# A two-layer decoder kernel: another order of calls in the attentions, zero regions cleared elsewhere, and dummy products ahead of transposes

**Trace summary.** One profiled execution on the slowest core, in us unless ns is written; L12 is line 12 of the kernel. 1 busy time (PEld: TensorE's weight loads), 2 busy tenths in 40 slices (PEclk: granted clock), 3 DMA queues, 4 the chain that ended last, 5 costly groups with the idle time before them and its releaser, 6 DMA issues.

```text
span 175.3 us, 3374 instructions; the slowest of 8 cores (171.6 to 175.3 us)
## 1 busy us (share of the span) xinstructions
PE 163.8 (93%) x1144; PEld 144.1 (82%) x1144; DVE 118.1 (67%) x354; ACT 91.7 (52%) x236; POOL 85.2 (49%) x115
## 2 busy tenths in 40 slices
PE   7999999999998999989999997999996999999564
PEld 7987898885786899769998996999993877899353
DVE  4437551747779854544996799999988288558262
ACT  2105682826788986337346564887333387310710
POOL 3206400794258699311874878699507022024322
PEclk9999978996999999999999999999999999999999
DMA  4999999999400057000000000000000000000001
GB/s 139 201 297 315 326 320 344 304 348 297 163 10 2 0 202 297 0 0 0 4 0 2 0 4 0 0 0 4 2 0 0 4 0 0 0 6 0 0 0 62
DMA packets 4241, 16.01 MB, mean 91 GB/s; under 512 B 1120, under 2 KB 1536, under 8 KB 3200
## 3 DMA queue, kind: packets, MB, share of 16 engines
q1 hardware_dynamic: 3936, 15.72, 27.9%
q10 hardware_dynamic: 288, 0.07, 0.2%
HBM read 15.53 MB, written 0.26 MB: 90 GB/s over the span
## 4 chain that ended last, share of the span: by engine, by line
PE 80%; DVE 8%; ACT 4%; issue 4%; POOL 3%; DVEq 0%; ACTq 0%; POOLq 0%
PE PS L904 19%; PE PS L1210 15%; PE PS L1085 6%; PE PS L911 6%; PE PS L1048 4%; PE PS L973 4%; PE PS L1238 4%; PE PS L1067 3%; PE PS L1225 3%; PE PS L964 2%; PE PS L1350 2%; DVE on_chip_X L1760 2%; PE PS L1317 2%; POOL on_chip_halves L483 1%; PE PS L918 1%
## 5 line engine op out<-in xcount | busy, mean ns | idle before, releaser
L1210 PE MATMUL PS<-on_chip_halves 128*128 128x256 f32 x258 | 35.3, 287 | 0.0
L1210 PEld LDWEIGHTS PS<-on_chip_halves 128*128 128x128 f32 x258 | 32.7, 192 | 0.6 <-issue 0.3
L483 POOL TENSOR_TENSOR on_chip_halves<-on_chip_e_gu,on_chip_halves 128x512 fp32r<-128x512 f32 x16 | 21.9, 1372 | 7.0 <-ACT on_chip_halves L675 6.7
L411 POOL TENSOR_TENSOR on_chip_ln_rs<-on_chip_ln_varsb,on_chip_mhalf 128x1 f32<-128x1 f32 x12 | 6.8, 566 | 28.1 <-DVE on_chip_ln_varsb L1442 28.0
L1760 DVE SCALAR_TENSOR_TENSOR on_chip_X<-PS,on_chip_comb_sb,on_chip_X 128x256 f32<-128x256 f32 x34 | 14.7, 475 | 0.5 <-PE PS L1225 0.2
L571 ACT ACTIVATE on_chip_xnT<-PS 128x256 f32<-128x256 f32 x12 | 4.5, 380 | 20.1 <-PE PS L918 19.7
L1238 PE MATMUL PS<-on_chip_halves 128*128 128x256 f32 x90 | 13.2, 284 | 1.2 <-POOL on_chip_halves L488 1.2
L775 ACT ACTIVATE on_chip_work<-PS 128x256 f32<-128x256 f32 (+1 forms) x22 | 8.3, 378 | 9.4 <-PE PS L1210 8.6
L1238 PEld LDWEIGHTS PS<-on_chip_halves 128*128 128x128 f32 x90 | 11.8, 192 | 1.4 <-POOL on_chip_halves L488 1.4
L1742 DVE TENSOR_TENSOR on_chip_work<-PS,on_chip_work 128x256 f32<-128x256 f32 (+1 forms) x22 | 9.2, 420 | 5.4 <-ACT on_chip_work L775 5.0
L488 POOL TENSOR_TENSOR on_chip_halves<-on_chip_e_dn,on_chip_halves 128x256 fp32r<-128x256 f32 x15 | 12.2, 812 | 0.5 <-ACT on_chip_halves L684 0.5
(11 more groups left out here) (204 smaller groups left out, 396.8 us busy)
## 6 DMA issues: line engine op xcount, KB each, us to landing
on_chip_e_gu<-e_gu SPq DMA_DIRECT2D x4, 1024.0 KB, 26.2
on_chip_e_dn<-e_dn SPq DMA_DIRECT2D x4, 512.0 KB, 28.6
on_chip_s_gu<-s_gu SPq DMA_DIRECT2D x1, 1408.0 KB, 17.8
on_chip_aw<-aw SPq DMA_DIRECT2D x2, 512.0 KB, 7.8
on_chip_xw<-xw SPq DMA_DIRECT2D x1, 1024.0 KB, 11.8
on_chip_mw<-mw SPq DMA_DIRECT2D x1, 1024.0 KB, 15.1
on_chip_late<-l_vg SPq DMA_DIRECT2D x1, 1024.0 KB, 6.7
on_chip_s_dn<-s_dn SPq DMA_DIRECT2D x1, 768.0 KB, 20.0
```

What stands on the lines that cost most here:

```text
L483: gp.tensor_tensor(half_of(wgu_low[b % NW], b), gate_up_of(b), half_of(wgu_high[b % NW].bitcast(F32), b), ALU.subtract).then_inc(S["w_low" ...
L1210: m = pe.matmul(ps, half_of(w[b % NW], b)[:, g, c, :], x[:, c, :, :].rearrange("p t k -> p (t k)"), start=(i == 0), stop=(i == len(steps) ...
```

**Old kernel.**

| what | value |
|---|---|
| time, median of 3 | 177.63 us (177.29 to 178.99) |
| the profiled execution's own time | 177.09 us |
| its span, slowest of 8 cores (core 7) | 175.3 us |
| spans of the eight cores | 171.6 to 175.3 us |
| mean granted TensorE clock, core 7 / cores 1 and 3 | 0.981 / 1.000 |
| TensorE busy (matmul) | 163.8 us, 93% of the span |
| VectorE, ScalarE, GpSimd busy | 118.1, 91.7, 85.2 us |
| chain that ended last: TensorE, VectorE, ScalarE, GpSimd | 80%, 8%, 4%, 3% |

**Reference program.**

```python
x = x + L0_attn(ln(x))        # causal softmax attention, 16 heads of 16, scores * rel_emb[distance]
x = x + L0_xattn(ln(x), ctx)  # 16 heads; keys and values at full, half and quarter length, summed, gated
x = x + L0_ffn(ln(x))         # shared silu expert of 704, and 16 experts of 128, the top 2 weighted
x = x + L1_attn(ln(x))        # gated linear attention, 4 heads
#   g = log_sigmoid(x @ Wgk1.T @ Wgk2.T + bgk2) / 32; bi = cumsum(g)
#   o_t = q_t^T S_t, S_t = diag(exp(g_t)) S_(t-1) + k_t v_t^T
#   (o * rsqrt(mean(o * o) + eps) * rms_w * silu(x @ Wg.T)) @ Wout.T
x = x + L1_xattn(ln(x), ctx)  # one head, softmax over the valid keys
x = x + L1_ffn(ln(x))         # ternary weights
```

**Patch.** Most of it puts calls of the engines' lists in another order, in the self attention, the cross attention, the linear attention and the last layer norm. The zeroed regions and some buffers of the linear attention lie elsewhere, so that GpSimd can clear them once the routing is done (`comb`), and the clearing stands ahead of the two layer norms' powers. `gap_warm` puts 5 and 4 products of 128x128, whose results nobody reads, ahead of the two sequences' transposes.

```diff
         g_t1 = slots(768, DC, P)
-        g_v = slots(1024, DV)
+        g_v = [part(base, DV) for base in (1024, 6144)]
         g_gate = slots(1536, DV)
-        g_at = slots(2048, 2, 2, P)
-        g_sq = slots(3072, H1, P)
-        g_gk = slots(3584, P)
-        g_ss = slots(3712, H1)
-        g_rr = slots(3720, H1)
-        g_qx = [part(8192 + t * 2048, DC, NCB, 2, CB) for t in range(T)]
+        g_at = [part(base, 2, 2, P) for base in (5120, 7168)]
+        g_sq = [part(base, H1, P) for base in (3072, 2048)]
+        g_gk = [part(base, P) for base in (3584, 2560)]
+        g_ss = [part(base, H1) for base in (3712, 2688)]
+        g_rr = [part(base, H1) for base in (3720, 2696)]
+        g_qx = [part(base, DC, NCB, 2, CB) for base in (7680, 8192)]
         g_kx = [part(8704 + t * 2048, KX) for t in range(T)]
...
             keys_by_head(1,1)
+            x_sum_low(1,1)
             x_shift_low(1,0)
-            x_sum_low(1,1)
             x_shift_low(1,1)
+            dn_low(0)
             x_sum_low(1,2)
...
             bias(L_X,0,"x_bo")
+            bias(L_X,1,"x_bo")
             x_sum_low(1,3)
-            dn_low(0)
             x_shift_low(1,3)
+            w_low(0)
+            ln(L_E,0)
+            ln(L_E,1)
             dn_low(1)
-            w_low(0)
+            dn_low(2)
             w_low(1)
             w_low(2)
-            bias(L_X,1,"x_bo")
-            dn_low(2)
-            ln(L_E,0)
-            ln(L_E,1)
             for b in range(NW, NB):
...
 
-                gp.wait_ge(S["x_done"], nth(L_E, 0))
-                gp.memset(part(4096 * t + 2048, 2 * 2 * P), 0.0).then_inc(S["atz"], 1)
-                gp.memset(part(8192 + 2048 * t, 512), 0.0).then_inc(S["atz"], 1)
+                gp.wait_ge(S["comb"], 2)
+                gp.memset(part((5120, 7168)[t], 2 * 2 * P), 0.0).then_inc(S["atz"], 1)
+                gp.memset(part((7680, 8192)[t], 512), 0.0).then_inc(S["atz"], 1)
 
...
 
+            g_zeros(0)
+            g_zeros(1)
             ln(L_G,0)
             ln(L_G,1)
-            g_zeros(0)
-            g_zeros(1)
             g_dk(1)
...
             bias(L_M,1,"m_bo")
+            ln(L_F,0)
+            ln(L_F,1)
             bias(L_F,0,"f_b")
             bias(L_F,1,"f_b")
-            ln(L_F,0)
-            ln(L_F,1)
 
...
             a_vals(0)
+            a_vals(1)
+            a_exp(0,0)
             a_queries(1)
-            a_exp(0,0)
-            a_vals(1)
-            x_sig()
+            a_pTs(0,0)
             a_exp(0,1)
-            a_pTs(0,0)
             a_exp(0,2)
...
             a_pTs(0,3)
+            x_sig()
             a_exp(1,0)
+            x_k()
+            a_ctxT(0)
             a_exp(1,1)
             a_exp(1,2)
-            a_ctxT(0)
-            x_k()
+            a_exp(1,3)
             a_pTs(1,0)
...
             a_pTs(1,2)
-            a_exp(1,3)
             copy_T(L_X,0)
...
             x_exp(0,1)
+            x_exp_low(0,1)
             x_pTs(0,0,0)
-            x_exp_low(0,1)
             x_pTs(0,0,1)
-            w_high(0)
             x_pTs(0,1,0)
...
             x_exp_low(0,2)
+            x_exp(0,3)
+            x_exp_low(0,3)
+            x_pTs(0,2,0)
             dn_high(0)
-            x_exp(0,3)
-            x_pTs(0,2,0)
-            x_exp_low(0,3)
+            x_exp(1,0)
             x_pTs(0,2,1)
-            x_exp(1,0)
             x_pTs(0,3,0)
+            x_pTs(0,3,1)
+            x_exp_low(1,0)
             x_exp(1,1)
-            x_exp_low(1,0)
-            x_pTs(0,3,1)
             x_exp_low(1,1)
-            dn_high(1)
+            w_high(0)
             x_pTs(1,0,0)
+            x_pTs(1,0,1)
             x_exp(1,2)
-            x_pTs(1,0,1)
-            w_high(1)
-            w_high(2)
             x_ctxT(0)
-            x_exp_low(1,2)
             x_pTs(1,1,0)
             x_pTs(1,1,1)
-            dn_high(2)
+            x_exp_low(1,2)
+            x_exp(1,3)
             x_pTs(1,2,0)
-            x_exp(1,3)
             x_exp_low(1,3)
...
             x_ctxT(1)
+            e_x_high(0)
+            w_high(1)
+            w_high(2)
             m_k()
-            e_x_high(0)
+            copy_T(L_E,0)
+            e_x_high(1)
+            dn_high(1)
+            dn_high(2)
+            copy_T(L_E,1)
             m_vals()
-            e_x_high(1)
-            copy_T(L_E,0)
-            copy_T(L_E,1)
 
...
             exp_ln_table()
+            m_keys()
             copy_T(L_G,0)
-            m_keys()
+            copy_T(L_G,1)
             g_gk1(0)
-            copy_T(L_G,1)
             g_gk1(1)
...
             g_abs(1)
+            g_eq(0)
             g_exp(1)
+            g_ek(0)
             g_ln(1)
-            g_ek(0)
             g_qks(0)
             g_qks(1)
-            g_eq(0)
+            g_ek(1)
             g_eq(1)
-            g_ek(1)
             g_values(0)
             g_silu(0)
+            g_values(1)
             g_silu(1)
-            g_values(1)
             g_squares(0)
...
             a_values(0)
+            a_values(1)
             a_q(1)
-            a_values(1)
             a_turn(0,0)
             a_scores(1)
+            a_turn(0,1)
             a_av(0,0)
-            a_turn(0,1)
             a_turn(0,2)
...
             a_turn(1,1)
+            x_v_low()
             a_turn(1,2)
-            x_v_low()
             ln_T(L_X,0)
             a_turn(1,3)
+            a_av(1,0)
             x_q(0)
-            a_av(1,0)
+            a_av(1,1)
             x_scores(0,0)
-            a_av(1,1)
             a_av(1,2)
...
             x_scores(1,0)
-            x_av(0,1,1)
             x_turn(0,2,0)
...
             x_scores(1,1)
+            x_av(0,1,1)
+            x_turn(0,3,0)
             x_av(0,2,0)
-            x_turn(0,3,0)
             x_turn(0,3,1)
...
             x_av(0,3,0)
+            x_av(0,3,1)
             x_turn(1,0,0)
-            x_av(0,3,1)
             x_turn(1,0,1)
...
             x_turn(1,1,0)
+            x_turn(1,1,1)
+            x_ctx_T(0)
             x_av(1,0,0)
-            x_ctx_T(0)
             x_av(1,0,1)
-            x_turn(1,1,1)
             x_out(0)
...
             x_ctx_T(1)
+            x_out(1)
             ln_T(L_E,0)
-            x_out(1)
             m_values()
...
 
+            def gap_warm(n):
+
+                pe.wait_ge(S["acc"], NE - 1)
+                keep_warm(n, 5)
+
+            m_fold()
             m_bias()
-            m_fold()
+            gap_warm(5)
             ln_T(L_G,0)
+            gap_warm(4)
             ln_T(L_G,1)
+            g_qks(0)
             g_gk1(0)
-            g_qks(0)
             g_gk1(1)
             g_z(0)
+            g_z(1)
+            g_gates(0)
+            g_gates(1)
             g_qks(1)
-            g_z(1)
             g_values(0)
-            g_gates(0)
             g_values(1)
-            g_gates(1)
             g_scores(0)
...
             a_lowest(1,1)
+            a_norm(0)
             a_lowest(1,2)
             a_lowest(1,3)
-            a_norm(0)
             x_values()
...
             ln_stats(L_X,1)
-            x_gate()
             ln_apply(L_X,1)
...
             x_max(1,0)
+            x_negate(1,0)
             x_max_low(1,0)
-            x_negate(1,0)
             x_max(1,1)
...
             x_max(1,2)
-            x_max_low(1,2)
             x_negate(1,2)
             x_norm(0,1)
+            x_max_low(1,2)
+            x_gate()
             x_max(1,3)
...
             x_norm(1,0)
+            x_norm(1,1)
             ln_stats(L_E,0)
-            x_norm(1,1)
             ln_apply(L_E,0)
...
             g_sums(0)
+            g_dq(0)
+            g_min(1)
             g_dk(0)
-            g_min(1)
             g_sums(1)
-            g_dq(0)
             g_dq(1)
...
             gated(0)
+            gated(1)
             mean_square(0)
-            gated(1)
             g_add(0,0)
...
             g_add(0,2)
```

**Predicted.** TensorE was taken to bound nearly the whole kernel, so only its idle waits could give time. Terms: 0.5 + 0.6 + 0.2 - 0.3 = 1.0, with smaller waits about 1.3 us, giving 176.3 us, range 174.7 to 177.9.

**Effect.** The kernel now needs 1.8% more time.

The changed kernel takes 180.65 us (median of 4, 180.52 to 180.71), the kernel before 178.31 us in the same set (177.63 us over its first three). The ratio is 1.0176, with a 95% interval of 1.0144 to 1.0208: slower by 1.8%, outside the range of 174.7 to 177.9 us.

The account below looks back on a forecast made before the run.

Parts of the forecast that it names:

- three small gains at waits of TensorE: Ahead of the score products 0.5 us, at the linear attention's start 0.6 us, in the tail 0.1 to 0.2 us.
- the wait at about 52 us: TensorE's 0.55 us idle ahead of the score products at 56.14 us; earlier exponentials were to give back 0.5 us.
- the clock: Granted clock, called unforecastable: core dips at 20 to 26 and 38 to 44 us, 1.1 and 1.5 us, might move.
- The wait at the start of the linear attention: Transposes at 134.12 us wait for a 1.04 us normalisation beside GpSimd's memsets; clearing regions earlier should remove 0.6 us.
- The dummy products: Ahead of the linear attention's transposes: fill idle time, give nothing, as the clock is already 1.00 at 134 to 138 us.
- weight splits that ScalarE does later: Before the transposes at 76.50 us: two splits ahead of the last copy may delay it some 0.3 us, charged.
- A late expert layer: Weight splits 10 us later delay the expert layer, GpSimd passes it on; 2 us lost would make 178.6 us.
- The end of the kernel: The tail, with GpSimd's root ahead of the bias, may give 0.1 to 0.2 us.

**Why the prediction was wrong.**

The prediction said 176.3 us, 1.3 us less than 177.6, from three small gains at waits of TensorE. The kernel came out 1.8% slower, at 180.65 us. Two steps failed: the wait at about 52 us, said to shrink by 0.5 us, grew by 0.7 us; and the clock, priced at nothing, cost the slowest core 3.4 us more than before. At full clock the kernel is 0.2 us longer (core 3, 171.6 and 171.8 us), where 1.3 us less was forecast.

**The main cause.** In the new order of the cross attention TensorE idles 1.26 us at about 52 us where it had idled 0.55 us, and behind that its granted clock was 0.63 from 52 to 66 us in four of eight cores, which costs such a core 5.1 us. The time is that of the slowest core, and in all four executions two or three cores had a mean clock of 0.962; of the 200 cores in the 25 timed executions of the kernel before none had a mean clock that low except those at about 0.82, and with the gap filled 3 of 88 had, where in the kernel is not on record. With only the attentions' order changed the kernel took 1.0187 of the time before (1.0131 to 1.0244); with only their order put back, 0.9902 (0.9846 to 0.9959). With two of ScalarE's calls swapped back the idle time was 0.55 us, and with ten products put into the gap it was none, and in neither did any core have that low stretch. Over both kernels with 1.26 us of idle time it came in 9 of 16 cores of the profiled executions, over the six others in 0 of 48; so chance, or a low clock that comes whatever the order, doesn't explain it. The Trainium skill, in "TensorE: Matmul & The Clock Gate", section "What's actually happening", says that the gate follows how busy TensorE has been recently; the runs agree: with the gap filled with useless products the clock from 52 to 66 us was 1.00 where it had been 0.63.

**Step by step.**

- The idle gap of TensorE at about 52 us (at 56 us in the slowest core of the kernel before) was to shrink from 0.55 us to almost nothing, since ScalarE's exponentials stand earlier: wrong in sign. The step looked at the exponentials alone and found them standing earlier in ScalarE's list. They could not start earlier: their bias comes from a negation on VectorE that ended at 51.10 us in core 3, at full clock, before and at 51.01 us after, whatever its place, as it lasts until GpSimd's product of 1.90 us is done. So the exponentials started at 51.05 in place of 51.13 us, and the copy behind them, which needed nothing but TensorE's turns, now waited for them too. The gap grew from 0.55 to 1.26 us. Its length alone is not what the new order costs at full clock: the last transposes ahead of the expert layer start at 72.77 us before and at 73.50 us after, and still at 73.58 us with the two calls swapped back and at 73.61 us with the gap filled; where these 0.7 us go was not shown. The Trainium skill, in "SBUF — State Buffer", section "Who interferes with whom", says that a `tensor_scalar` of VectorE can need the port pair shared with GpSimd and is then blocked for the whole of a GpSimd instruction that was issued first, and a `tensor_reduce` never. The trace agrees: the negation, a `tensor_scalar` on 128x4, took 1.73 us beside the product and 0.17 us where no GpSimd instruction ran beside it, while the reductions beside the product before took their usual 0.41 and 0.28 us.
- The clock was named as what can't be forecast and then priced at nothing, with a chance of 8% for a kernel slower by over 1%: this was the step that failed in size. A gap was priced by its own length alone. The trace of the kernel before had the relation ready in the cores that were not looked at: five of eight had a low stretch at 131 to 136 us, just behind waits of 0.65 and 1.05 us, each for 1.7 us. The prediction read the clock of core 7 alone, which was one of the three without it, and put its two early dips at 1.1 and 1.5 us from windows that cut them short; each cost 1.7 us.
- The wait at the start of the linear attention was to shrink by 0.6 us, with the zero regions cleared earlier: right in size. The second normalisation fell from 1.04 to 0.41 us, and with the attentions' old order and no dummy products the wait ahead of the second transposes was 0.42 us where it had been 1.05 us. What the step missed is that the low stretch at 131 to 136 us went with it. From the expert layer's one wait of TensorE to the next layer's transposes core 3 took 53.83 us before and 53.39 us after (105.85 to 159.68, and 106.57 to 159.96): 0.44 us less. With the attentions' old order and without the dummy products it took 52.90 us, 0.93 us less than before, so the new order of the linear attention gave some 0.3 us besides and the dummies took part of the gain back.
- The dummy products were to fill idle time, at no cost and for no gain: half wrong. They did nothing for the clock at their own place: without them no core had the stretch at 131 to 136 us either. All eleven cores with a low stretch at 161 to 170 us are in the five kernels with the dummies (40 cores, two of them not readable there) and none in the three without them (24 cores); whether the dummies bring it on was not shown. But a product is two records and takes about 220 ns (the first five took 1.11 us up to the transposes), so five and four of them are longer than the waits of 0.65 and 0.42 us. The stretch from the expert layer's wait to the next layer's transposes took 52.90 us without them (106.07 to 158.97) and 53.38 us with them (106.08 to 159.46), in kernels otherwise equal, both with the attentions' old order: 0.48 us.
- 0.3 us were charged for weight splits that ScalarE does later, ahead of its last copy of transposed rows: not there. From the last transposes of the attentions to the expert layer's wait core 3 took 33.08 us before (72.77 to 105.85) and 33.07 us after (73.50 to 106.57). A late expert layer, named as the strongest way to a slower kernel, did not happen.
- The end of the kernel was to give 0.1 to 0.2 us, and gave 0.07 us. From the last transposes to the end of core 3's span it was 4.99 us before (166.61 to 171.6) and 4.92 us after (166.88 to 171.8).

**A second cause.** With the self attention's start in the new order a low stretch at 22 to 31 us stood in 19 of 32 cores over four kernels, with the old start in 4 of 32. It costs 1.7 or 3.4 us. In the profiled execution of the kernel with the gap filled, which still took 1.0066 of the time before, five of eight cores have it, and the slowest core, 176.1 us, lost 3.4 us there and 1.7 us at 165 to 170 us. TensorE shows no idle time ahead of it in the timeline at full clock; what in the new start brings it on was not shown.

**What stays open.** At this place the idle gap made the low clock possible and not certain, and the length of a gap doesn't tell where it comes. The same 1.26 us stood in all eight cores, and four had the stretch. TensorE waits 1.23 to 1.25 us in the expert layer too (at 106 us in core 3 before), in all 64 cores of the eight profiles, and no stretch of half clock follows in any. And the 1.22 us ahead of the transposes at about 160 us, the same in all kernels, had a low stretch behind them in some cores of four kernels and in none of four. Which cores it hits, what sets these gaps apart, and why other stretches appear at 36 to 45 us with the old start, wasn't found.

**What to carry to other kernels.**

Read the granted clock of every core, not of the slowest alone, and look for what stands ahead of each low stretch: an idle gap of about a microsecond on a TensorE that is otherwise busy can cost 5 us on the core that sets the time, though not every gap of that length does. Before a call is moved ahead in an in-order list, find out when its operands are there; if it must wait anyway, everything behind it in the list waits too, so a ready copy that feeds TensorE belongs ahead of it. Filler products kept the clock up behind the one gap where they were needed; count them by their whole length and against the wait that is there.

**What the runs showed that I had not expected.**

- Idle gaps of 1.05 and 1.26 us were followed by TensorE at half clock for 1.7 to 5.1 us of lost time in 17 of 32 cases (8 of 16 behind the 1.05 us, 9 of 16 behind the 1.26 us), where gaps of 0.42 us (8 cores) and 0.55 us (40 cores) at the same two places had nothing behind them. A gap of 1.23 to 1.25 us in the expert layer had no half clock behind it in any of 64 cores.
- A GpSimd product of 1.90 us stretched an operation on 128x4 of VectorE from 0.17 to 1.73 us, and GpSimd memsets of 0.52 us stretched one on 128x256 from 0.41 to 1.04 us.
- A float32 product of 128x128x128 shows as two matmul records, and ten took 2.45 us.
- Removing 0.7 us of idle time by swapping two calls of ScalarE back left the core at full clock as long as it was (172.1 against 171.8 us): the gap was worth only what the clock made of it.
